# A metaformer block on 8 cores: expert weights folded on TensorE, w_out loaded late, and some of VectorE's last work given to other engines

## The chip, the cores and the metric

The kernel runs on all 8 cores of one Trainium2 chip. Each core takes 4 of the 32 images and holds its own copy of the weights; the cores exchange nothing. The metric is the device time of the slowest core in microseconds (us).

## The reference

Cut to what matters. `ln` is a layer norm without scale (eps 1e-6 in `_ln_c`, 1e-5 elsewhere), and x is [32, 64, 64, 128].

```python
qkv = ln(x) @ w_qkv                      # 4 heads of 32
q = softmax(q, over the head's 32) / sqrt(32)
k = softmax(k, over the image's 4096 tokens)
context = einsum('bnhd,bnhe->bhde', k, v / 4096)
out = (context applied to q) @ w_out + b_out
x = x + ln(out) * ln_scale
t = ln(x)
p = softmax(t @ router_w + router_b); top 2 of 8 experts, renormalised
x = x + sum over the two of p_i * (t @ expert_w[i] + expert_b[i])
```

## The kernel before

A core's 16,384 tokens are 32 groups (`m`) of 512 tokens, 8 groups to an image; a group is a tile of 128 partitions by 4 blocks (`T`) of 128 columns. The whole program is a software pipeline written out by hand. `run_slots` walks through slots `n`; in slot n the step `name` works on group n - LAG[name], and the order of the steps inside a slot is a string for each engine in the table `ORDER`, with one entry for each phase (`PHASES`: boot from slot 0, fill from 3, r8 to r14, main from 15, drain from 34, tail from 42). Each engine runs its list in order, and semaphores join them.

The steps that matter here, with their slot for group m:

- `st1` (m), `rlog`, `rexp`, `nmean` (m): VectorE's statistics of x and ScalarE's reciprocal deviations `rs`. `xn1` (m+1): GpSimd normalises the group (4 instructions, L699). `x1t`: TensorE transposes it (L359). `hi1` and `lo1`: ScalarE makes the f16 high half (L512), VectorE the low half (L893). `kt`, `ket`, `ctx` (m+2, m+3): keys and context.
- `x2t`, `hi2`, `lo2` (m+13): the same for the second norm. `hi2` is ScalarE's f16 copy `x2h` (L584); `lo2` is VectorE's `x2l = t1 - x2h` (L973). `rout` is the router's logits, and `top`, `topi`, `oh` pick the experts.
- `experts` (m+15): for each of the 4 blocks two PSUM banks (4 experts each), three f16 products a bank (L479 to L481). VectorE weighs the first bank of a block into `acc` (`weigh`, 4 instructions, L1012), ScalarE the second into `prod` (`prod`, L605). Up to group 19 the first bank of the last block is ScalarE's as well (`prod3`, L616); from `ALL_ON_DVE = 20` on VectorE has it.
- `pairs`, `ysum`, `sum3`, `y` (m+16): GpSimd adds the products up (L751, L759, L766, L775). Where `prod3` runs, `pairs` and `ysum` are a quarter wider and `sum3` is there.

At the start `prepare` gets the weights ready. VectorE's first call, `split_wq_centre_wo`, finds the largest element of `wq`, through TensorE, so that `wq` can be split into f16 halves, and between those steps it centres `w_out` and `b_out`. Its list in slot 0 has a wait for three loads:

```python
dve.wait_ge(S["wq_in"], 16)
v.tensor_reduce(wmax[:, 0:1], wq[:, :], op=ALU.max, ...)
dve.wait_ge(S["wo_in"], 16 * 3)          # wo, bo, ln_s
```

The expert weights get their last row folded into the others (the last input channel carries the bias, since a normalised token sums to zero): GpSimd subtracts a row that a DMA has broadcast to all partitions (`we_last`, 512 KB read, and `wr_last`) from `we` in four quarters in slots 2 to 4 (L676), each after a wait for all four loads (`w_in`). Then they are scaled on GpSimd (`raw`, slot 9, L682), copied to f16 on ScalarE (`high`, slot 10), and the rest is taken on GpSimd (`low`, slot 11).

Of the kernel before, what the change touches and what calls it, by code (L numbers as in the profile page):

```python
# [50 lines left out]
PREPARE = dict(rows=(5, 6, 7, 8), wo=1, fold=(2, 3, 3, 4), cast=5, largest=6, top=7, scale=8, raw=9, high=10, mix=9, low=11, use=12)  # L51

ALL_ON_DVE = 20
# [21 lines left out]
    "r9": dict(
        pe=("ket prepare kt cturn mixp x1t ctx q cv"),
        act=("kexp ke cnt qexp shrink rlog nmean rexp prepare cn hi1"),
        pool=("xn1 prepare"),
        dve=("st1.0 st1.1 kmax qsum bound lo1 mix rk qmax cm csum qsub prepare qr"),
    ),  # L80
    "r10": dict(
        pe=("x1t mixp ket kt ctx q cturn prepare qt cv"),
        act=("shrink prepare kexp hi1 ke qexp nmean rlog rexp cn cnt qtc"),
        pool=("prepare xn1 qn"),
        dve=("st1.0 prepare lo1 st1.1 kmax qsum csum qr rk bound mix qmax cm qsub"),
    ),
    "r11": dict(
        pe=("cv x1t q ket mixp kt o cturn prepare ctx qt"),
        act=("kexp hi1 qexp prepare ke cn rlog rexp qtc nmean cnt shrink"),
        pool=("xn1 qn prepare"),  # L90
        dve=("prepare st1.0 st1.1 lo1 cm qmax mix qsum qsub qr kmax st3.0 rk st3.1 bound csum"),
    ),
    "r12": dict(
        pe=("q qt prepare cturn o x1t mixp ket kt cv ctx"),
        act=("shrink qexp kexp qtc hi1 nmean ke rlog cnt prepare cn rexp"),
        pool=("qn xn1 prepare"),
        dve=("mix rk st1.0 x2.0 x2.1 x2.2 x2.3 qmax st2.0 st2.1 qsum cm st1.1 st3.0 st3.1 qr lo1 kmax prepare qsub bound "
            "csum"),
    ),
    "r13": dict(  # L100
        pe=("qt x1t q kt x2t o prepare rout ket cv ctx mixp cturn"),
        act=("cnt cn qexp prepare kexp qtc hi1 shrink hi2 ke rlog nmean rexp e2"),
        pool=("qn xn1 prepare xn2 gap"),
        dve=("x2.0 x2.1 x2.2 qsum x2.3 qr st1.0 qmax lo1 mix rk kmax lo2 st1.1 prepare st2.0 st2.1 top st3.0 st3.1 qsub "
            "bound topi csum oh cm"),
    ),
# [7 lines left out]
    "main": dict(
        pe=("qt experts.0.0 x1t experts.0.1 experts.1.0 q x2t mixp experts.1.1 experts.2.0 ket o rout ctx experts.2.1 kt "
            "experts.3.0 cturn experts.3.1 prepare cv"),
        act=("qtc hi1 kexp prod.0 e2p hi2 qexp prepare ke shrink prod.1 nmean rlog rexp cn prod.2 cnt e2 prod3 prod.3"),
# [6 lines left out]
        pe=("experts.0.0 prepare mixp qt experts.0.1 experts.1.0 ket q x2t experts.1.1 ctx experts.2.0 o cturn "  # L124
            "experts.2.1 rout experts.3.0 cv experts.3.1"),
        act=("kexp qtc e2p shrink ke prod.0 qexp prod.1 hi2 cn cnt rlog prod.2 nmean rexp prod3 prod.3 e2 prepare"),
        pool=("qn xn2 pairs ysum gb gc sum3 y gap prepare gate"),
        dve=("x2.0 weigh.0.0 x2.1 finish.0 weigh.0.1 mix x2.2 weigh.0.2 x2.3 weigh.0.3 weigh.1.0 st2.0 weigh.1.1 r2 qmax "
            "weigh.1.2 qsub st2.1 qsum weigh.1.3 csum finish.1 rk weigh.2.0 lo2 weigh.2.1 st3.0 st3.1 weigh.2.2 top "
            "weigh.2.3 weigh.3.0 qr cm weigh.3.1 prepare topi weigh.3.2 oh weigh.3.3"),  # L130
# [926 lines left out]
```

## Time and profile before

| | |
|---|---|
| time, median of 3 runs | 431.79 us (431.15 to 432.83) |
| the profiled execution's own time | 431.64 us |
| its span, slowest core (core 3) | 429.9 us (all cores 427.7 to 429.9) |
| busy: TensorE, VectorE, ScalarE, GpSimd | 390.2, 397.8, 333.4, 358.3 us |

The span runs from the first to the last instruction of the core; the execution's own time is 1.7 us longer. Busy time is a union of an engine's instructions; on VectorE and TensorE an instruction's own duration overlaps its successor's start, so the distance between two starts is what one costs in a dense stretch. Slots are found in the trace by VectorE's first weighing of a group: group 0's is at 89.19 us (slot 15), group 19's at 307.44 (slot 34), group 21's at 328.78 (slot 36), group 25's at 369.57 (slot 40), group 31's at 417.58 (slot 46).

### The profile page before, as it was taken

What the parts mean: (1) busy time and instruction counts of PE and PEld (TensorE: products, weight loads), DVE (VectorE), ACT (ScalarE), POOL (GpSimd) and SP (SyncE); (2) the same over time, 40 slices, a digit from 0 to 9 for tenths busy, and PEclk for the clock granted to TensorE, in tenths of its full rate; (3) what the DMA queues carried; (4) which work ended last, traced back from release to release, by engine and by line L of the source; (5) the groups of instructions that cost most, each with busy time, mean ns of one, the idle gap of its engine ahead of it and who ended that gap; (6) DMA issues with size and microseconds to landing.
All of it is one profiled execution on the core that took longest, in us unless ns stands there. A gap on an engine that the chain in (4) does not pass through costs nothing. (4 is left out here: it accounts for less than half of the span.)

```text
span 429.9 us, 10930 instructions; the slowest of 8 cores (427.7 to 429.9 us)
## 1 busy us (share of the span) xinstructions
PE 390.2 (91%) x2698; PEld 254.5 (59%) x2698; DVE 397.8 (93%) x1530; ACT 333.4 (78%) x1045; POOL 358.3 (83%) x568
## 2 busy tenths in 40 slices
PE   3479788789999999999999999999999999999883
PEld 3247666666666666666667666666665555544321
DVE  1669889999999999999999999999999999999987
ACT  1267756669998899999988999998887776777773
POOL 3188755549999899999998999998889888888973
...
GB/s 113 146 72 79 71 26 51 25 2 2 50 50 52 49 52 51 50 50 52 36 44 44 28 52 51 26 26 27 25 27 27 26 27 27 25 49 27 27 49 49
DMA packets 12369, 18.92 MB, mean 44 GB/s; under 512 B 1427, under 2 KB 4243, under 8 KB 12308
## 3 DMA queue, kind: packets, MB, share of 16 engines
...
q10 hardware_dynamic: 580, 0.40, 0.6%
...
## 5 line engine op out<-in xcount | busy, mean ns | idle before, releaser
L605 ACT ACTIVATE prod<-px,gate 128x128 f32<-128x128 f32 x512 | 149.8, 399 | 14.0 <-PE px L481 12.7
L1012 DVE SCALAR_TENSOR_TENSOR acc<-px,gate,acc 128x128 f32<-128x128 f32 x324 | 110.5, 341 | 1.4
L479 PE MATMUL px<-we_h,x2h 128*128 128x512 f16 x256 | 96.9, 378 | 5.6 <-DVE acc L1012 4.5
L481 PE MATMUL px<-we_h,x2l 128*128 128x512 f16 x256 | 97.0, 379 | 0.0
L480 PE MATMUL px<-we_l,x2h 128*128 128x512 f16 x256 | 96.9, 379 | 0.0
L751 POOL TENSOR_TENSOR prod<-prod 128x1280 f32<-128x1280 f32 (+1 forms) x31 | 84.0, 2710 | 4.8 <-ACT prod L605 4.7
L699 POOL TENSOR_SCALAR xn<-xa,nmean,rs 128x128 f32<-128x128 f32 x128 | 55.6, 449 | 18.9 <-ACT rs L565 16.8
L716 POOL TENSOR_SCALAR xn<-x,nmean,rs 128x128 f32<-128x128 f32 x128 | 55.4, 448 | 1.0 <-ACT rs L565 1.0
L441 PE MATMUL pq<-mix,qt 128*128 128x256 f32 x224 | 54.6, 387 | 0.3
L479 PEld LDWEIGHTS px<-we_h,x2h 128*128 128x128 f16 x256 | 24.8, 97 | 39.8 <-issue 30.8
L359 PE MATMUL t<-ident,xn 128*128 128x128 f32 x256 | 40.0, 280 | 9.1 <-POOL xn L699 8.6
L441 PEld LDWEIGHTS pq<-mix,qt 128*128 128x128 f32 x224 | 40.6, 190 | 8.7 <-issue 3.0
L759 POOL TENSOR_TENSOR prod<-prod 128x640 f32<-128x640 f32 (+1 forms) x31 | 45.0, 1451 | 0.7
L481 PEld LDWEIGHTS px<-we_h,x2l 128*128 128x128 f16 x256 | 24.9, 97 | 30.3
L775 POOL TENSOR_TENSOR acc<-acc,prod 128x512 f32<-128x512 f32 x31 | 39.3, 1267 | 3.1 <-DVE acc L1012 0.6
L1012 DVE SCALAR_TENSOR_TENSOR acc<-px,gate,x 128x128 f32<-128x128 f32 x108 | 37.2, 344 | 3.3 <-PE px L481 2.5
L706 POOL TENSOR_TENSOR qn<-qe,qr 128x512 f32<-128x512 f32 x32 | 33.5, 1047 | 7.4 <-DVE qr L918 7.4
L359 PEld LDWEIGHTS t<-ident,xn 128*128 128x128 f32 x256 | 29.8, 144 | 16.3 <-POOL xn L699 10.5
L404 PE MATMUL t<-xn,ke 128*128 128x129 f32 x256 | 36.9, 287 | 1.7 <-ACT ke L533 1.1
L404 PEld LDWEIGHTS t<-xn,ke 128*128 128x128 f32 x256 | 32.1, 195 | 4.0 <-ACT ke L533 3.8
L886 DVE SCALAR_TENSOR_TENSOR x<-pq,rs,xa 128x128 f32<-128x128 f32 x112 | 33.8, 339 | 0.0
L480 PEld LDWEIGHTS px<-we_l,x2h 128*128 128x128 f16 x256 | 24.9, 97 | 10.3
...
## 6 DMA issues: line engine op xcount, KB each, us to landing
xa<-in_x SPq DMA_DIRECT2D x32, 256.0 KB, 3.5
out<-acc SPq DMA_DIRECT2D x31, 256.0 KB, 2.3
...
```

The source lines that it names most:

```text
L359: last = nc.tensor.transpose(dst[:, tile_of(t)], src(t), ident[:, :])
L404: last = mm(ctx_ps(m), ke[:, m % 2, tile_of(t)], xn1[:, m % XN, t, :], start=(t == 0), stop=(t == T - 1))
L441: last = mm(attention_banks(m)[:, t * 2 * P:(t + 1) * 2 * P], qt[:, m % 2, tile_of(t)], mix[:, b % 2, :], start=True, stop=True)
L479: mm(bank, hi, we_h[:, w], start=True, stop=False)
L480: mm(bank, hi, we_l[:, w], start=False, stop=False)
L481: mm(bank, lo, we_h[:, w], start=False, stop=True).then_inc(S["exps" if half else "expv"], 1)
L605: last = af(prod[:, m % 2, e, tile_of(t)], unit_bank(m, 2 * t + 1)[:, e * P:(e + 1) * P], ACT.Copy, scale=gate[:, m % 2, t, HALF + e:HALF ...
L699: last = gp.tensor_scalar(xn1[:, m % XN, t, 0:P], xa[:, m % XA, tile_of(t)], nmean[:, n % 2, LN1 + t:LN1 + t + 1], rs[:, n % 2, LN1 + t:LN ...
L716: last = gp.tensor_scalar(xn2[:, m % 2, tile_of(t)], x2[:, m % X2, tile_of(t)], nmean[:, n % 2, LN2 + t:LN2 + t + 1], rs[:, n % 2, LN2 + t ...
L751: gp.tensor_tensor(prod[:, r, 0:2, groups], prod[:, r, 0:2, groups], prod[:, r, 2:4, groups], ALU.add).then_inc(S["pairs"], 1)
L759: gp.tensor_tensor(prod[:, r, 0, groups], prod[:, r, 0, groups], prod[:, r, 1, groups], ALU.add).then_inc(S["ysum"], 1)
L1012: v.scalar_tensor_tensor(out=a, in0=unit_bank(m, 2 * t)[:, e * P:(e + 1) * P], scalar=gate[:, m % 2, t, e:e + 1], in1=x2[:, m % X2, tile_o ...
```

## The change

**At the start.** The loads of `wo`, `bo` and `ln_s` leave ScalarE's queue, where they stood right behind `wq`, and go to SyncE's queue behind the first four groups and the expert weights. `we_last` and `wr_last` are no longer loaded; the biases `be` and `br` (4 KB and 32 B, one partition) are loaded early instead of late. VectorE's first call is `split_wq`, without the wait for `wo_in`; the means of `wo` and `bo` are taken in slot 5, and GpSimd does the centring and scaling (slots 5 and 8). The fold is now a product on TensorE with a constant matrix, plus a one-row product that adds the bias, into the PSUM bank pair `px[:, 0:1024]`, one quarter of 256 columns in each of slots 3 to 6. ScalarE takes both the f16 half and the scaled f32 copy from PSUM in slot 9; GpSimd no longer folds or scales, and takes the low half in slots 10 to 12.

**At the end.** From group 21 on `lo2` is ScalarE's: TensorE adds minus `x2h` to the bank that holds the transposed x2 (`sub2`, one product of 512 columns), and ScalarE copies the remainder to f16. Groups 24, 26, 28 and 30 get `prod3` back: their last block's first bank is weighed by ScalarE and summed by GpSimd. The order tables of all phases are written anew; in main they differ only by `sub2` and ScalarE's `lo2`, which do nothing before group 21.

The core of the diff:

```diff
-PREPARE = dict(rows=(5, 6, 7, 8), wo=1, fold=(2, 3, 3, 4), cast=5, largest=6, top=7, scale=8, raw=9, high=10, mix=9, low=11, use=12)
-ALL_ON_DVE = 20
+PREPARE = dict(rows=(1, 2, 3, 7), mean=5, centre=6, wo=8, fold=(3, 4, 5, 6), largest=7, top=8, scale=9, high=9, mix=9, free=10, low=(10, 11, 11, 12), use=12)
+FOUR_ON_DVE = (20, 21, 22, 23, 25, 27, 29, 31)
+REST_ON_ACT = {2: (21, 32)}
...
     "fill": dict(
-        pe=("kt ket prepare x1t cv mixp ctx cturn"),
+        pe=("prepare cv cturn mixp ket kt x1t ctx"),
...
             def prepare(n):
+                for k, at in enumerate(PREPARE["fold"]):
+                    if n == at:
+                        if k == 0:
+                            pe.wait_ge(S["foldm"], 2)
+                            pe.wait_ge(S["zeroed"], 3)
+                            pe.wait_ge(S["w_in"], 16 * 4)
+                            mm(folded_wr, fold[:, :], wr[:, :], start=True, stop=False)
+                            mm(folded_wr, last_row[:, :], br[:, :], start=False, stop=True)
+                        quarter = slice(k * 2 * P, (k + 1) * 2 * P)
+                        mm(folded_we[:, quarter], fold[:, :], we[:, quarter], start=True, stop=False)
+                        mm(folded_we[:, quarter], last_row[:, :], be[:, quarter], start=False, stop=True).then_inc(S["folded"], 1)
...
                 if n == PREPARE["high"]:
-                    act.wait_ge(S["escaled"], 3)
-                    act.wait_ge(S["eraw"], 2)
-                    nc.scalar.copy(we_h[:, :], we).then_inc(S["ehigh"], 1)
-                    nc.scalar.copy(wr_h[:, :], wr[:, :]).then_inc(S["ehigh"], 1)
+                    act.wait_ge(S["escaled"], 2)
+                    af(we_h[:, :], folded_we, ACT.Copy, scale=wscale[:, 1:2])
+                    af(wr_h[:, :], folded_wr, ACT.Copy, scale=wscale[:, 2:3])
+                    af(we, folded_we, ACT.Copy, scale=wscale[:, 1:2])
+                    af(wr[:, :], folded_wr, ACT.Copy, scale=wscale[:, 2:3]).then_inc(S["ehigh"], 1)
...
+            def remain_x2(m):
+                if not rest_on_act(2, m):
+                    return
+                pe.wait_ge(S["hi2"], m + 1)
+                if rests_before(2, m) == 0:
+                    pe.wait_ge(S["minus"], 1)
+                mm(t1[:, :], minus_i[:, :], x2h[:, m % 4, :], start=False, stop=True, skip_group_check=True).then_inc(S["sub2"], 1)
...
+            def rest2(m):
+                if not rest_on_act(2, m):
+                    return
+                act.wait_ge(S["sub2"], rests_before(2, m) + 1)
+                nc.scalar.copy(x2l[0:P - 1, m % 4, :], t1[0:P - 1, :]).then_inc(S["lo2"], 1)
```

**VectorE from its first statistics on.** Before, between the largest element of `wq` (`wmax`) and that of all rows (`row_max`):

```order
L860 BN_STATS st<-xa 128x6 x2
L791 TENSOR_REDUCE wmax<-wq 128x1
L793 TENSOR_REDUCE mean_w<-wo 128x1
L794 TENSOR_REDUCE mean_w<-bo 128x1
L796 TENSOR_REDUCE row_max<-px 1x1
L798 TENSOR_SCALAR mean_w<-mean_w 128x2
L800 TENSOR_SCALAR wgmax<-px 128x1
L802 RECIPROCAL wscale<-wgmax 128x1
L803 TENSOR_SCALAR sigma<-wgmax 128x1
L804 TENSOR_SCALAR sigma<-wgmax 128x1
L806 TENSOR_SCALAR wo<-wo,mean_w 128x128
L807 TENSOR_SCALAR bo<-bo,mean_w 128x128
```

Now:

```order
L901 BN_STATS st<-xa 128x6 x2
L845 TENSOR_REDUCE wmax<-wq 128x1
L847 TENSOR_REDUCE row_max<-px 1x1
L849 TENSOR_SCALAR wgmax<-px 128x1
L851 RECIPROCAL wscale<-wgmax 128x1
L852 TENSOR_SCALAR sigma<-wgmax 128x1
L853 TENSOR_SCALAR sigma<-wgmax 128x1
L855 SCALAR_TENSOR_TENSOR wq_l<-wq,wscale,wq_h 128x256
L901 BN_STATS st<-xa 128x6 x2
```

The two means stood ahead of `row_max`, and the centring of `wo` and `bo` ahead of `wq_l`; now neither stands in slot 0.

**TensorE in slots 3 and 4 of the fill** (`px<-ident,ket` is `ket`, `t<-ident,xn` is `x1t`, `t<-xn,ke` is `ctx`). Before:

```order
L390 MATMUL pq<-x1h,wq_h 128x512
L391 MATMUL pq<-x1h,wq_l 128x512
L392 MATMUL pq<-x1l,wq_h 128x512
L359 MATMUL px<-ident,ket 128x128 x4
L359 MATMUL t<-ident,xn 128x128 x4
L404 MATMUL t<-xn,ke 128x129 x4
L390 MATMUL pk<-x1h,wq_h 128x512
L391 MATMUL pk<-x1h,wq_l 128x512
L392 MATMUL pk<-x1l,wq_h 128x512
L359 MATMUL px<-ident,ket 128x128 x4
```

Now, from `x1t` of slot 2 on (`pq<-wr,fold` to `px<-be,last_row` are the fold):

```order
L376 MATMUL t<-ident,xn 128x128 x4
L521 MATMUL pq<-wr,fold 128x8
L522 MATMUL pq<-br,last_row 128x8
L524 MATMUL px<-prod,fold 128x256
L525 MATMUL px<-be,last_row 128x256
L376 MATMUL px<-ident,ket 128x128 x4
L413 MATMUL pq<-x1h,wq_h 128x512
L414 MATMUL pq<-x1h,wq_l 128x512
L415 MATMUL pq<-x1l,wq_h 128x512
L376 MATMUL t<-ident,xn 128x128 x4
L427 MATMUL t<-xn,ke 128x129 x4
L524 MATMUL px<-prod,fold 128x256
```

The fold stands first in each slot, ahead of `ket`, `kt` and the `x1t` that the next statistics wait for.

**GpSimd in slot 40**, where it sums group 24. Before:

```order
L741 TENSOR_TENSOR gate<-oh,r 128x32
L706 TENSOR_TENSOR qn<-qe,qr 128x512
L716 TENSOR_SCALAR xn<-x,nmean,rs 128x128 x4
L751 TENSOR_TENSOR prod<-prod 128x2x512
L759 TENSOR_TENSOR prod<-prod 128x512
L728 TENSOR_TENSOR oh<-oh,e 128x4x8
L733 TENSOR_TENSOR oh<-oh 128x4x8
L775 TENSOR_TENSOR acc<-acc,prod 128x512
```

Now:

```order
L775 TENSOR_TENSOR gap<-top 128x4
L758 TENSOR_TENSOR qn<-qe,qr 128x512
L768 TENSOR_SCALAR xn<-x,nmean,rs 128x128 x4
L803 TENSOR_TENSOR prod<-prod 128x1280
L780 TENSOR_TENSOR oh<-oh,e 128x4x8
L811 TENSOR_TENSOR prod<-prod 128x640
L785 TENSOR_TENSOR oh<-oh 128x4x8
L818 TENSOR_TENSOR acc<-prod,x 128x128
L793 TENSOR_TENSOR gate<-oh,r 128x32
L827 TENSOR_TENSOR acc<-acc,prod 128x512
```

Both sums are a quarter wider, the sum of the last block (`acc<-prod,x`) has come in, and the gate follows it.

## Rows read from the trace of the kernel before

**Rows 1.** Busy us by stretch: PE, PEld, DVE, ACT, POOL; then PEclk, DMA share, GB/s.

```profile
0.00:40.63 40.63, 24.54 (x129) 17.16 (x130) 22.24 (x60) 18.38 (x50) 21.48 (x59) 0.83 0.48 108
40.63:63.10 22.47, 18.94 (x146) 15.18 (x146) 18.79 (x48) 13.91 (x33) 16.07 (x28) 0.92 0.20 47
63.10:307.44 244.34, 239.04 (x1752) 164.20 (x1751) 240.27 (x941) 212.40 (x667) 221.13 (x347) 1.00 0.14 39
307.44:328.78 21.34, 20.64 (x147) 13.15 (x146) 20.99 (x86) 17.73 (x61) 18.17 (x24) 1.00 0.07 26
328.78:369.57 40.79, 38.04 (x259) 21.59 (x257) 40.60 (x173) 29.19 (x98) 33.81 (x49) 1.00 0.08 28
369.57:417.58 48.01, 43.82 (x256) 21.47 (x253) 45.62 (x205) 36.72 (x128) 42.74 (x61) 1.00 0.08 30
```

**Rows 2.** Timeline of the start: start us, us, engine, line, operation, [idle before].

```profile
11.40 0.29 DVE L793 TENSOR_REDUCE mean_w<-wo 128x1 f32<-128x128 f32 x1 [6.11 <-DMA ln_s<-in_L_conv_ln_scale]
...
11.80 0.27 DVE L796 TENSOR_REDUCE row_max<-px 1x1 f32<-1x128 f32 x1
...
18.85 0.30 ACT L565 ACTIVATE rs<-lnv,ln_xs 128x4 f32<-128x4 f32 x1
...
22.35 0.73 POOL L676 TENSOR_TENSOR prod<-prod 128x256 f32<-128x256 f32 x1 [4.61 <-DMA wr_last<-in_L_ffn_router_w]
...
23.06 1.73 POOL L699 TENSOR_SCALAR xn<-xa,nmean,rs 128x128 f32<-128x128 f32 x4
```

**Rows 3.** DMA issued between 4.0 and 4.5 us: KB, us to landing.

```profile
xa<-in_x SPq DMA_DIRECT2D x1, 256.0 KB, 8.2
```

**Rows 4.** Timeline of one slot of the fill.

```profile
28.22 0.66 PE L359 MATMUL t<-ident,xn 128*128 128x128 f32 x4
...
28.91 0.59 ACT L512 CAST x1h<-t 128x512 f16<-128x512 f32 x1
...
29.40 0.30 ACT L565 ACTIVATE rs<-lnv,ln_xs 128x4 f32<-128x4 f32 x1
...
29.80 1.73 POOL L699 TENSOR_SCALAR xn<-xa,nmean,rs 128x128 f32<-128x128 f32 x4 [0.78 <-ACT rs L565]
```

**Rows 5.** Busy us of one slot of the fill, columns as in Rows 1.

```profile
26.43:29.80 3.37, 2.82 (x19) 2.06 (x19) 2.60 (x7) 2.62 (x8) 2.59 (x6) 1.00 0.23 67
```

**Rows 6.** Timeline of slots 9 and 10.

```profile
43.88 3.64 POOL L682 TENSOR_SCALAR prod<-prod,wscale 128x256 f32<-128x256 f32 x4
...
49.57 0.66 PE L359 MATMUL t<-ident,xn 128*128 128x128 f32 x4 [1.92 <-POOL xn L699]
```

**Rows 7.** Timeline of TensorE in slot 36, columns as in Rows 2.

```profile
343.39 1.97 PE L441 MATMUL pq<-mix,qt 128*128 128x256 f32 x8
```

**Rows 8.** Timeline of VectorE in slot 36.

```profile
344.33 0.35 DVE L1012 SCALAR_TENSOR_TENSOR acc<-px,gate,x 128x128 f32<-128x128 f32 x1
...
344.59 0.69 DVE L973 TENSOR_TENSOR x2l<-t,x2h 127x512 f16<-127x512 f32 x1
...
345.19 0.35 DVE L1012 SCALAR_TENSOR_TENSOR acc<-px,gate,acc 128x128 f32<-128x128 f32 x1
```

**Rows 9.** Groups by form from 280 us: names, shapes, xcount | busy us, mean ns.

```profile
L751 POOL TENSOR_TENSOR prod<-prod 128x1024 f32<-128x1024 f32 x11 | 25.9, 2358 | 2.2 <-ACT prod L605 2.2
...
L751 POOL TENSOR_TENSOR prod<-prod 128x1280 f32<-128x1280 f32 x4 | 11.6, 2903 | 2.6 <-ACT prod L605 2.6
...
L759 POOL TENSOR_TENSOR prod<-prod 128x512 f32<-128x512 f32 x11 | 14.0, 1271 | 0.6
...
L759 POOL TENSOR_TENSOR prod<-prod 128x640 f32<-128x640 f32 x4 | 6.2, 1548 | 0.2
...
L766 POOL TENSOR_TENSOR acc<-prod,x 128x128 f32<-128x128 f32 x5 | 2.3, 458 | 0.0
```

**Rows 10.** Timeline of VectorE in the last slot.

```profile
422.22 1.58 DVE L1023 TENSOR_TENSOR prod<-prod 128x512 f32<-128x512 f32 x1
...
426.06 0.68 DVE L1023 TENSOR_TENSOR prod<-prod 128x512 f32<-128x512 f32 x1
```

More of the change, by code:

```diff
@@ L74 @@
+        act=("kexp ke rlog nmean hi1 prepare shrink cnt cn rexp"),
+        pool=("xn1 prepare"),
+        dve=("st1.0 st1.1 prepare mix rk kmax qmax bound qsub csum cm lo1"),
     ),
     "r9": dict(
[L76 to L79, printed above, removed]
+        pe=("cturn ket prepare mixp cv kt x1t q ctx"),
@@ L80 @@
+        act=("cn shrink kexp qexp nmean rlog hi1 rexp ke cnt prepare"),
+        pool=("prepare xn1"),
+        dve=("st1.0 rk st1.1 prepare qmax kmax qsub bound cm lo1 qsum csum mix qr"),
     ),
     "r10": dict(
[L82 to L85, printed above, removed]
+        pe=("q x1t ket kt ctx qt cturn prepare mixp cv"),
@@ L86 @@
+        act=("shrink kexp hi1 ke rlog qexp rexp nmean cn cnt qtc prepare"),
+        pool=("xn1 qn prepare"),
+        dve=("st1.0 lo1 st1.1 qmax mix kmax csum rk qsum bound cm qr qsub prepare"),
     ),
     "r11": dict(
[L88 to L91, printed above, removed]
+        pe=("x1t kt q mixp cturn ket o ctx qt cv prepare"),
@@ L92 @@
+        act=("cn kexp hi1 qexp shrink prepare ke rlog cnt nmean rexp qtc"),
+        pool=("xn1 prepare qn"),
+        dve=("st1.0 lo1 cm prepare qmax mix rk qsum st1.1 qr kmax bound st3.0 st3.1 qsub csum"),
     ),
     "r12": dict(
[L94 to L98, printed above, removed]
+        pe=("q mixp cv cturn qt ket x1t o kt ctx prepare"),
@@ L99 @@
+        act=("kexp qexp shrink qtc ke prepare cn hi1 nmean rlog cnt rexp"),
+        pool=("prepare qn xn1"),
+        dve=("rk st1.0 x2.0 x2.1 qmax x2.2 x2.3 prepare st1.1 st2.0 qsum st2.1 qr mix lo1 st3.0 st3.1 qsub cm kmax csum "
+            "bound"),
     ),
     "r13": dict(
[L101 to L105, printed above, removed]
+        pe=("qt q mixp kt x1t prepare cturn x2t o cv ket sub2 rout ctx"),
@@ L123 @@
     "drain": dict(
[L124 to L130, printed above, removed]
+        pe=("experts.0.0 mixp prepare qt experts.0.1 experts.1.0 q ket x2t experts.1.1 experts.2.0 sub2 ctx o experts.2.1 "
+            "cturn experts.3.0 rout experts.3.1 cv"),
@@ L140 @@
+        pool=("xn2 pairs prepare gb ysum gc sum3 gate y gap"),
+        dve=("x2.0 weigh.0.0 weigh.0.1 weigh.0.2 weigh.0.3 weigh.1.0 weigh.1.1 weigh.1.2 x2.1 weigh.1.3 x2.2 x2.3 prepare "
+            "weigh.2.0 r2 st2.0 weigh.2.1 st2.1 lo2 weigh.2.2 weigh.2.3 st3.0 st3.1 weigh.3.0 top weigh.3.1 topi "
+            "weigh.3.2 finish.0 weigh.3.3 finish.1 oh"),
     ),
@@ L747, in sum_pairs @@
                     return
[L748 removed]
+                r, groups = m % 2, slice(0, (T + 1 if m not in FOUR_ON_DVE else T) * P)
                 pool.wait_ge(S["prod"], m * T + T)
```

216 lines of the change are left out of this document (115 added, 101 removed).

## The prediction

> **What bounds the kernel now.** I first read the busy times stretch by stretch [rows 1]. From 63 to 307 us VectorE and TensorE are both full (240.3 and 239.0 of 244.3 us) and GpSimd nearly so (221.1): no engine can give anything there, and the change leaves that stretch's order alone. The two ends differ. Up to 40.63 us, where slot 8 begins, VectorE is busy 22.2 us: 18.4 us are lost. From there to 63.10 it loses another 3.7. From 328.78 to 369.57 (slots 36 to 39) VectorE is busy 40.6 of 40.8 us while TensorE has 38.0, GpSimd 33.8 and ScalarE 29.2: VectorE alone is the limit. From 369.57 to 417.58 (slots 40 to 45) it has 45.6 of 48.0, GpSimd 42.7, TensorE 43.8, ScalarE 36.7.
>
> Then I read the timeline of the start for what the lost time waits for [rows 2]. VectorE stands 6.11 us before the mean of `wo`, until `ln_s` lands, and `row_max`, which the split of `wq` and every later step need, starts only at 11.80. The second group's load, issued at about 4.2 us, takes 8.2 us to land [rows 3]. GpSimd stands 4.61 us until `wr_last` lands, folds a quarter at 22.35, and normalises group 2 from 23.06, although its `rs` was ready at 18.85 + 0.30 = 19.15. Between these waits the fill runs with a fixed loop of one slot [rows 4]: `xn1` (1.73) feeds `x1t` (0.66), that `hi1` (0.59), behind which `rs` (0.30) is queued on ScalarE, which frees the next `xn1`. The `xn1` at 29.80 ends at 31.53, 3.31 us after the `x1t` at 28.22 began; with the handover a slot takes 3.37 us, with TensorE busy 2.82 of it [rows 5]. A last wait: the scaling on GpSimd (`raw`, 3.64 us at 43.88) stands ahead of `xn1`, and TensorE idles 1.92 us for it [rows 6].
>
> **The start, step by step.** (1) Without the wait for `ln_s`, `row_max` needs only the largest element of `wq`, whose reduction began at the end of the first statistics. `row_max` followed 0.40 us after the first mean and could have stood where the 6.11 us wait began (11.40 - 6.11 = 5.29) plus about 0.65 for TensorE's transposition (nearest row: an `x1t`, 0.66): 5.95 instead of 11.80, so 5.85 us. This needs group 1's load, not the 12.4 us of before, by about 8 us. It came behind the two broadcast reads on the other queue; with these gone I expect about 3 us instead of 8.2 (an estimate; bounds 2.5, as if alone, and 8.2, as if nothing helped, and then step 1 is worth 1). (2) GpSimd's wait for the weights goes: 23.06 - 19.15 = 3.9 us. (3) In slot 2 `kt` now stands ahead of `x1t`: minus 0.6. So group 2 is normalised 5.85 + 3.9 - 0.6 = 9.15 us earlier. (4) The fold is on TensorE, first in slots 3 to 6. An f32 product of 256 columns costs 0.49 us (four in 1.97 us [rows 7]); two a slot are 1.0 us. Hidden fully it costs 0, in a row 1.0; a slot of 3.37 has 0.55 free, so I take the rest, 0.4, and four slots cost 1.5 (bounds 0 and 4). At the half clock it costs more: a rival. Ahead of the first fold is a wait for `we`, `wr`, `be`, `br`, and behind it on TensorE `ket`, `kt`, `x1t`. The last of the old loads ended just before 22.35 [rows 2]; half of its bytes are gone and nothing else stands ahead, so I put the landing at 12 us, when TensorE arrives there (bounds 10 and 16; at 16 it costs 3). Then 7.65 us are left at slot 7. `wo`, `bo`, `ln_s` and the load of group 4 now land last; group 4 is due at about 18 us, so up to 1 us may be lost in slot 4, of which I take 0.2: 7.45. (5) With `raw` gone the 1.92 us stall goes. ScalarE gets two copies of 1,024 columns more than one (bounded by twice its 512-column copy, 0.59 [rows 4]: 1.2 us), at the end of slot 9, where `hi1` of slot 10 waits behind: I take 0.8 of it. Net 1.1. The 1.9 us of centring leave VectorE at a time when it idles, so they count in (1) alone; GpSimd takes them, where the folds (4 times 0.73) went away. Start: 7.45 + 1.1 = 8.5 us, bounds 4 and 11.
>
> **From 63 to 307 us:** the same work, only earlier: 0.
>
> **The end, step by step.** `lo2` is 0.60 us of VectorE (344.59 to 345.19), a weighing 0.26 (344.33 to 344.59) [rows 8]. Eleven `lo2` are 6.6 us, sixteen weighings (four in each of slots 39, 41, 43, 45) 4.1: 10.7 us leave VectorE. If it stayed the only limit, that would be the gain. It does not. TensorE gets one product of 512 f16 columns a slot; no row isolates its cost, the nearest is one instruction of [rows 7], 0.25. GpSimd gets, for each of groups 24, 26, 28, 30, 2.90 - 2.36 = 0.54 for `pairs`, 1.55 - 1.27 = 0.28 for `ysum` and 0.46 for `sum3` [rows 9]: 1.28 us, in slots 40, 42, 44, 46. ScalarE gets 0.6 a slot and four products more where VectorE lost them, and had 11 of 48 us free.
> Slots 34, 35: TensorE 20.6 of 21.3 us, so of the 1.2 us VectorE loses I take 0.6. Slots 36 to 38: VectorE 10.2 - 0.6 = 9.6, TensorE 38.0 / 4 + 0.25 = 9.75 at most, since its busy time holds some waiting: 0.5 each, 1.5. Slot 39: VectorE is down 1.6, TensorE sets about 9.4: 0.8. Slots 40 to 45: GpSimd 42.7 + 3 x 1.28 = 46.5 us, against 48.0 now and VectorE's 45.6 - 3.0 - 3.1 = 39.5: GpSimd is the limit, and it leaves 1.5, of which I take 0.5, since wide sums alternate with narrow ones and slots can't be averaged fully. The last slot: 0. End: 3.4 us, bounds 0 (each slot's slowest engine decides alone) and 8.
>
> The last slot has one question of its own. The same `pairs` form took VectorE 1.58 us while GpSimd was summing and 0.68 later [rows 10]. GpSimd's group 30 now lasts 1.28 us longer, and `finish.0` stands later too; the overlap can stay or go, so 0, bounds -0.9 and +0.9. The Trainium skill (SBUF — State Buffer, Who interferes with whom) says that a VectorE instruction with two SBUF inputs and a GpSimd instruction that reads SBUF exclude each other for a whole instruction; the 1.58 beside the 0.68 agrees, and by that rule alone work moved to GpSimd could cost 0.9 us here and nothing in slots 34 to 45, where VectorE's `weigh` has one input in PSUM.
>
> **Sum.** 8.5 + 3.4 = 11.9 us. The profiled execution's time is 431.64, its median 431.79, so the forecast is 431.6 - 11.9 = 419.7 us. What a measurement of this kernel can tell from no change is about 0.5%, 2.2 us.
>
> **Rivals.** *GpSimd takes the end back* (0.17): if slots 40, 42, 44 each wait for their wider sums, 3.8 us return and the end gives nothing; 431.6 - 8.5 = 423.1. For it: GpSimd is busy 42.7 of 48 already. Against: the narrow slots between have room.
> *The start gives half* (0.14): a late landing of the weights or of group 4, or TensorE bound by the fold at full clock: 431.6 - 4.5 - 3.4 = 423.7.
> *VectorE was the only limit* (0.11): TensorE's busy time in slots 36 to 39 is mostly waits for VectorE, so the end gives 7 and the start 10.5: 414.1.
> *Nothing shows* (0.04): the early waits are only replaced, since the loads land when they did, and the end as in the first rival: 430.5.
> *Slower* (0.03): TensorE's granted clock averages 0.83 up to 40.63 us [rows 1]. If it is at 1.2 GHz when the fold comes, a fill slot's TensorE work, 2.82 + 1.0 at 2.4 GHz, becomes 7.6 us against 3.37: 4.2 us lost a slot. Against it stand 10.0 us of the start (9.15 - 0.2 + 1.1) and 3.4 of the end, so it decides from the fourth slot on, and with five the time is 431.6 + 21.0 - 13.4 = 439.2. Against: TensorE now works from 6 us on with short gaps, where it stood idle for 6.2 us, and the old fill's slot at 26.43 us had the full clock [rows 5].
>
> **How the numbers follow.** The forecast has 0.51, its own range 416 to 422.5. The first three rivals lie at 423.1, 423.7 and 414.1; 415 to 425 holds the forecast's case and most of the first two, and leaves out about half of the third, 0.04 and 0.03 and the flanks: 8 in 10. Faster by over 0.5%, below 429.6: 0.93. Within: 0.04. Slower: 0.03.
>
> **What would show it.** Right: VectorE's `row_max` at about 6 us; group 2 normalised by 14 to 15 us; slot 15's first weighing at about 80.7 instead of 89.19; 218.25 us from there to slot 34's as before; slots 36 to 38 at 9.6 to 9.8 us each; GpSimd, not VectorE, the densest engine of slots 40 to 45. Wrong: a long wait of TensorE ahead of the first fold; a PEclk of 0.5 through the fill; a VectorE wait for group 4's load; slots 40 to 45 together longer than 48.0 us. The most likely error is the size of steps 1 and 4 and how far the last engines overlap.

## The result, and the profile after

The changed kernel takes 428.7 us (428.61 and 428.77) against 432.1 for the kernel before on the same chip: a ratio of 0.9924, 95% interval 0.9894 to 0.9953. It is 3.4 us faster, not 11.9. Two more of its executions, in which the cores of a die had a lower clock, are left out, as are all such executions of the runs below. The profiled execution took 428.61, its slowest core, core 0, a span of 426.4.

I cut each span in three, at the first weighing of slot 15 and at that of slot 34: start, main stretch, end. On the slowest cores:

| us | start | main | end | span |
|---|---|---|---|---|
| before, core 3 | 89.19 | 218.25 | 122.46 | 429.90 |
| after, core 0 | 86.19 | 218.11 | 122.06 | 426.36 |
| difference | -3.00 | -0.14 | -0.40 | -3.54 |

The mean over the eight cores is 88.57 before and 84.62 after for the start, 122.39 and 122.11 for the end. So the start gave 4.0 us on the average core and 3.0 on the slowest.

The start of the changed kernel, VectorE's timeline (start us, us, engine, line, operation, in brackets the idle time before it):

```profile
6.32 0.28 DVE L847 TENSOR_REDUCE row_max<-px 1x1 f32<-1x128 f32 x1 [0.36 <-PE px L361]
```

GpSimd's timeline of the same stretch:

```profile
14.21 1.75 POOL L751 TENSOR_SCALAR xn<-xa,nmean,rs 128x128 f32<-128x128 f32 x4 [2.42 <-ACT rs L606]
...
20.64 1.75 POOL L751 TENSOR_SCALAR xn<-xa,nmean,rs 128x128 f32<-128x128 f32 x4 [3.76 <-ACT rs L606]
25.58 0.45 POOL L751 TENSOR_SCALAR xn<-xa,nmean,rs 128x128 f32<-128x128 f32 x1 [3.20 <-ACT rs L606]
```

`row_max` comes at 6.32 instead of 11.80, group 2 is normalised at 14.21 instead of 23.06 [rows 2]: the first three steps came true. But groups 3 and 4 follow after 6.43 and 4.94 us, where the old loop took 3.37 [rows 5]. TensorE's timeline shows what stands there:

```profile
13.15 0.56 PE L521 MATMUL pq<-wr,fold 128*128 128x8 f32 x2 [0.20 <-DMA br<-in_L_ffn_router_b]
...
14.17 1.22 PE L524 MATMUL px<-prod,fold 128*128 128x256 f32 x2
15.32 1.22 PE L525 MATMUL px<-be,last_row 1*128 1x256 f32 x2
16.47 1.11 PE L376 MATMUL px<-ident,ket 128*128 128x128 f32 x4
...
18.66 1.06 PE L376 MATMUL t<-ident,xn 128*128 128x128 f32 x4
```

The wait for the weights is 0.20 us (`br`, the router's bias, lands last). The same four transpositions that took 0.66 us in the old fill [rows 4] take 1.11 and 1.06: this is the engine at 1.2 GHz. The busy us by stretch say so too (columns as in Rows 1; the first row runs to `xn1` of group 7, the next two are fill slots 3 and 4, from one group's `xn1` to the next's, then slots 34 and 35, 36 to 39, 40 to 45, and the last):

```profile
0.00:36.42 36.42, 30.05 (x146) 21.37 (x146) 19.70 (x53) 17.32 (x49) 21.08 (x59) 0.81 0.47 101
...
14.21:20.64 6.43, 6.43 (x22) 4.32 (x22) 1.94 (x6) 2.51 (x8) 2.67 (x7) 0.50 0.54 127
20.64:25.58 4.94, 4.94 (x28) 3.64 (x28) 2.56 (x7) 2.51 (x8) 1.74 (x4) 0.82 0.18 53
...
304.30:325.44 21.14, 20.59 (x149) 13.29 (x148) 19.60 (x85) 18.72 (x63) 17.80 (x23) 1.00 0.08 28
325.44:363.96 38.52, 36.63 (x260) 22.06 (x257) 37.73 (x165) 30.77 (x99) 33.01 (x48) 1.00 0.08 29
363.96:413.44 49.48, 44.75 (x261) 22.56 (x261) 41.62 (x187) 42.17 (x148) 46.77 (x66) 1.00 0.08 28
413.44:426.36 12.92, 5.14 (x21) 1.77 (x21) 9.39 (x22) 5.53 (x20) 6.14 (x4) 0.82 0.17 61
```

Against [rows 1] slots 34 and 35 gained 0.2 us, slots 36 to 39 gained 2.27, slots 40 to 45 lost 1.47, and the last lost 0.6 (12.32 before, 429.90 - 417.58). In slot 40 GpSimd has no gap at all and in slot 42 one of 0.43 us (slots 40, 41 and 42):

```profile
363.96:373.85 9.89, 9.20 (x55) 5.33 (x56) 8.71 (x41) 9.10 (x32) 9.89 (x15) 1.00 0.06 24
373.85:382.84 8.99, 8.41 (x53) 4.72 (x51) 7.44 (x35) 6.79 (x24) 7.73 (x13) 1.00 0.10 35
382.84:392.65 9.81, 8.45 (x50) 4.62 (x51) 8.44 (x40) 8.15 (x29) 9.38 (x15) 1.00 0.07 28
```

So I had two theories to test: the start of the slowest core lost about 4 us to TensorE's clock in its first fold slots (rival: the fold's work or its place), and the end's gain went to GpSimd through the four moved banks (rival: VectorE is the only limit).

### The profile page after: what moved, and what is told of

It is laid out like the page before. It is cut to its first block, busy times and chain, and to the rows that moved or that the text cites. A ratio compares the mean times of both kernels' runs of the same rounds, so it can differ in the third digit from the quotient of the medians.

```text
span 426.4 us, 10997 instructions; the slowest of 8 cores (423.6 to 426.4 us)
## 1 busy us (share of the span) xinstructions
PE 395.1 (93%) x2729; PEld 260.0 (61%) x2729; DVE 388.2 (91%) x1499; ACT 341.3 (80%) x1074; POOL 360.2 (84%) x572
## 4 chain that ended last, share of the span: by engine, by line
PE 67%; DVE 12%; issue 7%; ACT 7%; POOL 3%; DMA 2%; SPq 1%; DVEq 0%; ACTq 0%; POOLq 0%
PE pq L464 10%; PE px L510 10%; PE px L512 9%; PE px L511 9%; PE t L376 7%; PE t L427 5%; DVE acc L1057 4%; ACT prod L652 3%; PE t L382 2%; DVE st L901 1%; PE pk L413 1%; PE pq L399 1%; PE pq L401 1%; PE pq L400 1%; PE pk L415 1%
## 5 line engine op out<-in xcount | busy, mean ns | idle before, releaser
L1057 DVE SCALAR_TENSOR_TENSOR acc<-px,gate,acc 128x128 f32<-128x128 f32 x312 | 105.5, 338 | 1.8
L803 POOL TENSOR_TENSOR prod<-prod 128x1280 f32<-128x1280 f32 (+1 forms) x31 | 86.2, 2779 | 4.6 <-ACT prod L652 4.6
L811 POOL TENSOR_TENSOR prod<-prod 128x640 f32<-128x640 f32 (+1 forms) x31 | 46.0, 1483 | 0.1
L1057 DVE SCALAR_TENSOR_TENSOR acc<-px,gate,x 128x128 f32<-128x128 f32 x104 | 35.5, 341 | 7.4 <-PE px L512 6.8
L927 DVE SCALAR_TENSOR_TENSOR x<-pq,rs,xa 128x128 f32<-128x128 f32 x112 | 32.9, 339 | 0.0
L901 DVE BATCH_NORM_STATS2 st<-xa 128x6 f32<-128x256 f32 x64 | 26.0, 418 | 3.7 <-DMA xa<-in_x 3.6
L557 ACT ACTIVATE qe<-qe,zero_col,sigma 128x512 f32<-128x512 f32 x32 | 29.0, 906 | 0.0
```

The source lines that it names most:

```text
L803: gp.tensor_tensor(prod[:, r, 0:2, groups], prod[:, r, 0:2, groups], prod[:, r, 2:4, groups], ALU.add).then_inc(S["pairs"], 1)
L811: gp.tensor_tensor(prod[:, r, 0, groups], prod[:, r, 0, groups], prod[:, r, 1, groups], ALU.add).then_inc(S["ysum"], 1)
L1057: v.scalar_tensor_tensor(out=a, in0=unit_bank(m, 2 * t)[:, e * P:(e + 1) * P], scalar=gate[:, m % 2, t, e:e + 1], in1=x2[:, m % X2, tile_o ...
```

## The experiments

Each time is a median, with the ratio to the kernel before on the same chip. "Start" and "end" are means over eight cores, cut as above; the main stretch was 217.9 to 218.1 in every kernel. The intervals of the ratios leave a difference between two of these runs uncertain by about 1 us; where it is small, the traces decide.

### The two halves apart

*e1_start_only* is the changed kernel with the end of before:

```diff
-FOUR_ON_DVE = (20, 21, 22, 23, 25, 27, 29, 31)
-REST_ON_ACT = {2: (21, 32)}
+FOUR_ON_DVE = tuple(range(20, 32))
+REST_ON_ACT = {2: (32, 32)}
```

and the orders "main", "drain" and "tail" of the kernel before.

> The changed kernel with its end put back: the instruction orders of the main, drain and tail slots are those of before, x2's low half is VectorE's in every group, and VectorE does all four banks of groups 20 to 31. What is left of the change is the start. Theory A (my reading of the two traces: the start gives about 4 us, the end nearly nothing): 427.5 to 428.5, first weighing of group 0 at 83.5 to 86, and 122 to 122.5 from the main stretch's end to the end of the span. Theory B (the prediction's sum: start 8.5, end 3.4): the trace after has already shown the start's part short, so by B this kernel would stand some 3 us above the changed kernel, at about 431.5.

Measured: 428.49, ratio 0.9930 (0.9912 to 0.9947); start 84.89, end 123.04.

*e2_end_only* is the kernel before with `FOUR_ON_DVE`, `REST_ON_ACT`, `sub2` and the three orders of after.

> The kernel before with only the change's end: the orders of the main, drain and tail slots, x2's low half by TensorE and ScalarE from group 21 on, and the last bank of groups 24, 26, 28 and 30 on ScalarE and GpSimd. Theory A (GpSimd takes in slots 40 to 45 what VectorE gives up in slots 36 to 39): 431 to 432, slots 36 to 38 at 9.7 to 9.8 us instead of 10.2, slots 40 to 45 together at 49 to 50 instead of 48.0. Theory B (the prediction: the end gives 3.4): 428.2 to 428.8.

Measured: 430.96, ratio 0.9987 (0.9972 to 1.0002); start 88.17, end 122.29. Its stretches of slots 36 to 39, of 40 to 45, and the last, on core 3:

```profile
327.09:365.81 38.72, 36.65 (x260) 22.07 (x258) 37.79 (x165) 30.80 (x100) 32.94 (x48) 1.00 0.08 29
365.81:415.25 49.44, 44.87 (x261) 22.59 (x261) 41.54 (x187) 41.84 (x147) 46.65 (x66) 1.00 0.08 28
415.25:428.42 13.17, 5.14 (x21) 1.77 (x21) 9.40 (x22) 5.51 (x20) 6.15 (x4) 0.81 0.16 60
```

The start alone is worth all that the change brings; the end alone can't be told from nothing, with the same gain and loss inside it. The old end costs 0.6 us more behind the new start (123.04 against 122.39), over half of it in slot 36; the cause is open.

### The end: who takes it back

*e3_rest_only*, the changed kernel with one line:

```diff
-FOUR_ON_DVE = (20, 21, 22, 23, 25, 27, 29, 31)
+FOUR_ON_DVE = tuple(range(20, 32))
```

> The changed kernel, but VectorE keeps the last bank of all twelve groups 20 to 31; x2's low half stays with TensorE and ScalarE from group 21 on. Theory A (GpSimd sets slots 40, 42 and 46 through the four moved banks): these slots get shorter by about 0.9, 1.3 and 0.6 us, slots 40, 42 and 44 are then set by VectorE, the slots of the even groups 24 to 30 near 8.8 to 9.1, and the total is 0.5 to 2 us below the changed kernel. Theory B (VectorE is the only limit, so each bank it keeps costs its four weighings): four times four weighings of 0.28 us less what stood idle, 2 to 4 us slower than the changed kernel.

Measured: 426.53, ratio 0.9885 (0.9867 to 0.9902), 2.2 us below the changed kernel; end 120.73, 1.4 shorter. The rest of the 2.2 is no effect of this line: the slowest core's start came at 85.45 instead of 86.19, with the same work in it. Slots 40, 41, 42, then 40 to 45 and the last, on core 3:

```profile
363.88:373.34 9.46, 8.67 (x56) 5.00 (x55) 8.73 (x41) 8.02 (x27) 8.34 (x13) 1.00 0.07 28
373.34:382.81 9.47, 8.40 (x54) 4.75 (x53) 8.20 (x39) 7.15 (x25) 8.02 (x14) 1.00 0.09 31
382.81:391.84 9.03, 8.27 (x50) 4.65 (x51) 8.44 (x40) 6.64 (x24) 7.80 (x13) 1.00 0.08 29
363.88:413.03 49.15, 44.02 (x261) 22.27 (x259) 44.64 (x200) 38.56 (x133) 42.76 (x62) 1.00 0.08 29
413.03:424.52 11.49, 5.17 (x21) 1.72 (x21) 8.42 (x22) 5.06 (x18) 4.89 (x3) 0.83 0.18 66
```

Theory B misses: nothing got slower. Theory A has the direction, but not the balance. GpSimd is relieved of 4.0 us (46.8 to 42.8), and its slots do get shorter: slot 40 by 0.43, slot 42 by 0.78, the last by 1.4. But slots 39, 41 and 43, in which VectorE has its weighings back, get longer by 0.3 to 0.5 each, and 39 to 45 together are what they were: 9.27 + 49.48 = 58.8 with the banks moved, 9.74 + 49.15 = 58.9 without. What the banks of 24, 26 and 28 gain in one slot they cost in the next; the gain that stays is in the last slot.

*e7_group30* moves three banks and leaves the fourth:

```diff
-FOUR_ON_DVE = (20, 21, 22, 23, 25, 27, 29, 31)
+FOUR_ON_DVE = (20, 21, 22, 23, 25, 27, 29, 30, 31)
```

> The changed kernel, but group 30's last bank is VectorE's too, so that three groups (24, 26, 28) are moved. Theory A (group 30's products and sums on GpSimd run beside VectorE's last sums and stretch them): the stretch from group 31's first weighing to the end comes down from 12.9 to 11.5 us, slot 45 stays near 6.5, the total is 1.0 to 1.4 us below the changed kernel. Theory B (the last slot's length is that of VectorE's own chain and the copy of x2's low half on ScalarE): the last stretch stays at 12.3 or more and slot 45 grows by the four weighings kept, up to 1.1 us.

Measured: 426.47, ratio 0.9886 (0.9860 to 0.9911); end 120.65, the last slot 11.56 us: all that *e3_rest_only* gave, as Theory A had it. The two timelines of VectorE in the last slot, both of core 0, say why. First the changed kernel's:

```profile
413.44 0.35 DVE L1057 SCALAR_TENSOR_TENSOR acc<-px,gate,x 128x128 f32<-128x128 f32 x1 [1.74 <-PE px L512]
...
419.72 1.74 DVE L1068 TENSOR_TENSOR prod<-prod 128x512 f32<-128x512 f32 x1
...
422.56 0.68 DVE L1068 TENSOR_TENSOR prod<-prod 128x512 f32<-128x512 f32 x1
```

then that of this run:

```profile
418.22 0.68 DVE L1068 TENSOR_TENSOR prod<-prod 128x512 f32<-128x512 f32 x1
...
420.00 0.68 DVE L1068 TENSOR_TENSOR prod<-prod 128x512 f32<-128x512 f32 x1
```

and GpSimd's of the changed kernel:

```profile
414.48 2.89 POOL L803 TENSOR_TENSOR prod<-prod 128x1280 f32<-128x1280 f32 x1 [1.65 <-ACT prod L652]
417.44 1.54 POOL L811 TENSOR_TENSOR prod<-prod 128x640 f32<-128x640 f32 x1
419.06 0.45 POOL L818 TENSOR_TENSOR acc<-prod,x 128x128 f32<-128x128 f32 x1
419.65 1.26 POOL L827 TENSOR_TENSOR acc<-acc,prod 128x512 f32<-128x512 f32 x1
```

With group 30's bank moved, GpSimd's last sum runs from 419.65 to 420.91, and VectorE's first sum beside it takes 1.74 us instead of 0.68: 1.06 us. Without it GpSimd's last sum has ended (418.01) before VectorE's first begins (418.22). The other 0.4 lies ahead of it: from the slot's first weighing to that sum it is 6.28 us (419.72 - 413.44) instead of 5.88 (418.22 - 412.34), behind the bank's four products on ScalarE (1.16 us at 412.21). The Trainium skill (SBUF — State Buffer, Who interferes with whom) says that a VectorE instruction with two inputs in SBUF contends with a GpSimd instruction that reads SBUF; the 1.74 and the 0.68 agree.

*e10_rest_short* and *e11_all* stand on the best version by then (e6_clock_rest, below) and give `x2`'s low half back to VectorE from group 27 on, in the orders of after:

```diff
-REST_ON_ACT = {2: (21, 32)}
+REST_ON_ACT = {2: (21, 27)}
```

> The best run so far, with x2's low half by TensorE and ScalarE for groups 21 to 26 alone (slots 34 to 39) and VectorE's again from group 27 on. With the move in all groups slots 40 to 42 take 9.46, 9.46 and 9.03 us with no engine over 8.8 busy, against 9.05, 8.79 and 8.50 before. Theory A (in the drain the moved low half lengthens a chain through TensorE and ScalarE where VectorE was not the limit): slots 40 to 42 come down to 26.3 to 27 us together, total 1 to 1.6 us lower. Theory B (the new instruction order of the drain is what costs it): slots 40 to 42 stay within 0.3 us, or get longer by the 0.6 us a slot that VectorE takes back.

Measured: 430.57, ratio 0.9981 (0.9966 to 0.9997), 7 us slower than e6_clock_rest; end 127.58. Slots 40 and 41 on core 0:

```profile
360.01:373.02 13.01, 10.14 (x55) 5.97 (x54) 9.40 (x42) 7.62 (x26) 8.33 (x13) 0.87 0.06 21
373.02:384.35 11.33, 8.20 (x53) 4.64 (x52) 8.88 (x41) 6.66 (x24) 8.05 (x14) 1.00 0.07 25
```

VectorE's timeline in slot 40:

```profile
362.78 0.69 DVE L1029 TENSOR_TENSOR x2l<-t,x2h 127x512 f16<-127x512 f32 x1 [1.40 <-ACT x2h L636]
363.39 0.34 DVE L1068 SCALAR_TENSOR_TENSOR acc<-px,gate,acc 128x128 f32<-128x128 f32 x1
...
369.37 0.76 DVE L912 BATCH_NORM_STATS2 st<-pq 128x6 f32<-128x256 f32 x2 [1.48 <-PE pq L473]
```

In the changed order `lo2` is VectorE's seventh step. While it is ScalarE's, VectorE passes it; given back, it holds VectorE 1.40 us for ScalarE's `x2h`, the weighings queue behind it, and TensorE stands 2.37 us for them. Then TensorE's clock falls too: the eight instructions that took 1.97 us in [rows 7] take 3.15.

```profile
366.18 3.15 PE L473 MATMUL pq<-mix,qt 128*128 128x256 f32 x8
```

Core 0's slot 41 has the same stall at the full clock and takes 11.33; on core 7 that slot has a granted clock of 0.87 and takes 13.01. Against 9.46 in *e3_rest_only* the stall costs 1.9 us a slot, and the clock 1.7 more where it falls. So Theory B, and harder than it said: this order belongs to this division of work.

> Both edits together. Theory A: both gains add, total 420.5 to 421.5. Theory B: the total stays at 423 to 423.5.

Measured: 429.75, ratio 0.9972 (0.9950 to 0.9994); the same stall, no addition.

*e12_late* gives slots 40 and 41 both the work and the order of the kernel before (with the idle work and the order of slots 8 and 9 from below):

```diff
-REST_ON_ACT = {2: (21, 32)}
+REST_ON_ACT = {2: (21, 22, 23, 24, 25, 26, 29, 30, 31)}
...
-(34, 'drain'), (42, 'tail')
+(34, 'drain'), (40, 'late'), (42, 'tail')
```

> The run with idle work, all four banks on VectorE and the bound first, and in slots 40 and 41 (x2's low half of groups 27 and 28) both the work and the instruction order of the kernel before; TensorE and ScalarE keep the low half of groups 21 to 26 and 29 to 31. In the run with the move cut short, slot 40 took 13.0 us: VectorE met the low half early in its order and stood 1.40 us for ScalarE's rounding of x2, while the order of the kernel before has the low half in the middle of the slot. Theory A (the move is worth it only where VectorE is the limit, and an order fits one division of work): slots 40 and 41 take 9.0 and 8.8 us instead of 9.46 each, and the total is 0.8 to 1.2 us below the same kernel with the move in all groups, 421.5 to 423. Theory B (slots 40 and 41 are set by what slot 39 leaves behind): 18.5 us or more for the two, no gain.

Measured: 421.96, ratio 0.9775 (0.9763 to 0.9788): 9.8 us faster than before, the best of all. End 119.92. Slots 40 and 41 on core 4:

```profile
360.11:369.16 9.05, 8.56 (x55) 4.84 (x54) 9.03 (x43) 7.13 (x25) 8.59 (x14) 1.00 0.09 31
369.16:378.20 9.04, 8.29 (x53) 4.61 (x51) 8.39 (x40) 6.49 (x24) 7.77 (x13) 1.00 0.08 31
```

The two take 18.1 us instead of 18.9, and the end is 0.8 shorter than in e9_bound_first (120.75), as Theory A had it. So of the 1.47 us that slots 40 to 45 lost, 0.8 lies with order and low half in slots 40 and 41. In slot 40 VectorE is full again (9.03 of 9.05) and the slot is still shorter than the 9.46 with a relieved VectorE. Order and work changed together here, so the 0.8 can't be given to one of them.

### The start: the clock

*e4_clock* adds work that nothing reads ahead of the first fold:

```diff
-WARM_UP = 8
+WARM_UP = 9
+IDLE_WORK = (2, 0)
+IDLE_WORK_K = 3
...
+                if m < 2:
+                    for _ in range(IDLE_WORK[m]):
+                        mm(px[:, 1024:1024 + P], ident[:, :], ones[:, :], start=True, stop=True)
```

> The changed kernel with work on TensorE that nothing reads: two products of 128 columns ahead of the first turn of group 0 and three ahead of its first k projection, and nine instead of eight ahead of the start, so that TensorE is busier before the first fold. Theory A (the first fold slots take 6.4 and 4.9 us because the granted clock is at 1.2 GHz in them): if the clock stays at 2.4 GHz slots 3 and 4 come down to 3.6 to 3.9 us and the total is about 4 us below the changed kernel; if the clock still falls, no change. Theory B (the fold's four products and their place ahead of the turn and the projection cost this at either clock): slots 3 and 4 stay above 4.5 us at a granted clock near 1.0.

Measured: 426.55 (426.49 to 428.13), ratio 0.9883 (0.9862 to 0.9904). The eight cores of the profiled execution, 428.13, split by themselves: on cores 0, 6 and 7 the clock held, on the others not. The fold on TensorE of core 0:

```profile
12.96 0.70 PE L532 MATMUL px<-prod,fold 128*128 128x256 f32 x2
13.59 0.69 PE L533 MATMUL px<-be,last_row 1*128 1x256 f32 x2
```

and of core 5, in the same execution:

```profile
13.40 0.56 PE L529 MATMUL pq<-wr,fold 128*128 128x8 f32 x2 [1.16 <-DMA br<-in_L_ffn_router_b]
...
14.42 1.22 PE L532 MATMUL px<-prod,fold 128*128 128x256 f32 x2
15.57 1.22 PE L533 MATMUL px<-be,last_row 1*128 1x256 f32 x2
```

From there group 3 is normalised at 17.20 on core 0 and at 20.89 on core 5, slot 3 having taken 3.36 and 7.40 us, and the starts are 81.21 and 86.20. The time is that of the slowest core, so the gain shows only in part: 2.1 us by the medians, 0.5 in this execution. Where the clock held, the next wait came up on some cores: on core 6 VectorE stood 2.08 us for group 4's load, and slot 4 took 4.85 us.

*e5_clock_more* fills the gaps that the five cores still had:

```diff
-IDLE_WORK = (2, 0)
-IDLE_WORK_K = 3
+IDLE_WORK = (3, 2)
+IDLE_WORK_K = 5
+IDLE_WORK_FOLD = 3
```

> As the run with idle work, with more of it in the gaps that were left (three products ahead of group 0's turn, five ahead of its k projection, two ahead of group 1's turn, three ahead of the first fold). In that run three cores of eight (0, 6, 7) had the fold's products at 0.69 us for two and fill slot 3 at 3.36, five had them at 1.22 and slot 3 at 6.7 to 7.4; the five stand still for 0.79 and 1.16 us ahead of the fold. Theory A (the clock is what the first fold slots cost): all eight cores have 0.69 us, the first weighing of group 0 comes at 81 to 82.5 on all, and the total is 3 to 4 us below the changed kernel. Theory B (the three cores had another cause, such as an earlier load): the added 2 to 3 us of products delay the start and the first weighing comes at 84 to 87 on most.

Measured: 425.09, ratio 0.9843 (0.9808 to 0.9877), 3.6 us below the changed kernel. All eight cores have the fold's pairs at 0.70 and 0.69, and the starts are 81.09 to 83.07, mean 82.06. From 5 to 10 us TensorE of core 0 is busy 4.63 us, against 1.88 in the changed kernel. Up to group 8's `xn1` (group 7's is at 32.82), and slots 3 to 5, on core 0:

```profile
0.00:36.46 36.46, 32.64 (x203) 26.02 (x204) 22.43 (x60) 19.68 (x55) 24.16 (x66) 1.00 0.43 111
14.66:18.36 3.70, 3.70 (x24) 2.71 (x24) 1.94 (x6) 2.51 (x8) 2.67 (x6) 1.00 0.28 86
18.36:21.99 3.63, 3.63 (x24) 2.65 (x24) 2.48 (x7) 2.52 (x8) 1.75 (x5) 1.00 0.29 69
21.99:25.61 3.62, 3.62 (x24) 2.64 (x24) 2.91 (x9) 2.51 (x8) 1.74 (x5) 1.00 0.32 77
```

*e8_fold_last* is the rival, the fold behind the slot's other work:

```diff
-        pe=("prepare cv cturn mixp ket kt x1t ctx"),
+        pe=("cv cturn mixp ket kt x1t ctx prepare"),
```

> The changed kernel with the fold behind the other work of a fill slot on TensorE instead of ahead of it. Theory A (the clock): the work ahead of the fold is still at 1.2 GHz, so slots 3 and 4 together still take 8 us or more, and the first weighing of group 0 stays within 1.5 us of the changed kernel. Theory B (the fold's place ahead of the turn of group 2 is what delays group 3): slots 3 and 4 come to 3.4 to 4 us each, and the total is 3 to 4 us below the changed kernel.

Measured: 430.25, ratio 0.9946 (0.9921 to 0.9972), not the 3 to 4 us gain of Theory B: 1.6 us above the changed kernel by the medians, with intervals that overlap; start 85.16. On core 2:

```profile
14.63 1.12 PE L376 MATMUL px<-ident,ket 128*128 128x128 f32 x4 [1.87 <-ACT ket L562]
...
20.28 1.22 PE L524 MATMUL px<-prod,fold 128*128 128x256 f32 x2
...
27.34 0.72 PE L524 MATMUL px<-prod,fold 128*128 128x256 f32 x2
```

The transposition ahead of the fold is already slow (1.12), and on core 2 slots 3 and 4 take 4.79 and 7.95 us; on core 0 they are 4.78 and 5.36. From group 2's `xn1` to group 7's the mean over the cores is 21.1 us, against 20.9 in the changed kernel. So the place changes little on average; the clock had fallen before it, as Theory A said. On core 2 it fell for longer, and its first weighing came at 88.28 instead of 84.86, more than the 1.5 us that Theory A allowed.

*e6_clock_rest* joins the idle work of e5_clock_more and the one line of e3_rest_only.

> The same idle work and VectorE keeping the last bank of all groups 20 to 31. Theory A (the two losses are independent: clock at the start, GpSimd at the end): both gains add, start as in the run with more idle work and 120.7 us from the main stretch's end to the end of the span, the total about 5 to 6 us below the changed kernel, near 423. Theory B (the start's gain is taken back by a later stretch): under 4 us.

Measured: 423.42, ratio 0.9814 (0.9789 to 0.9839), 5.3 us below the changed kernel; start 82.47, end 120.78, each within 0.4 us of the run with that edit alone. The two losses are independent and add.

*e9_bound_first* is e6_clock_rest with VectorE's order changed in slots 8 and 9:

```diff
-dve=("st1.0 st1.1 prepare mix rk kmax qmax bound qsub csum cm lo1"),
+dve=("st1.0 st1.1 prepare mix rk kmax bound qmax qsub csum cm lo1"),
...
-dve=("st1.0 rk st1.1 prepare qmax kmax qsub bound cm lo1 qsum csum mix qr"),
+dve=("st1.0 rk st1.1 prepare kmax bound qmax qsub cm lo1 qsum csum mix qr"),
```

> The best run so far (idle work at the start, VectorE with all four banks of groups 20 to 31), with VectorE's order in slots 8 and 9 changed so that the k maximum and the bound stand ahead of the q maximum. In the changed kernel slots 7 and 8 run 5.1 us each from one split to the next instead of 3.9, with VectorE 0.79 and 1.25 us idle ahead of the q maximum and TensorE 1.07 us idle ahead of the turn that waits for the k exponentials. Theory A (that order is where the missing 1.6 us of the start went): first weighing of group 0 at 80.5 to 81.5 instead of 82 to 83, total 1 to 2 us lower. Theory B (the slots are long through ScalarE's four scaling copies and the chain behind them, or what is gained there is waited for again by slot 14): no change within 0.4 us.

Measured: 423.68, ratio 0.9823 (0.9790 to 0.9857), not to be told from e6_clock_rest; start 81.79. From group 7's `xn1` to the first weighing it is 49.3 to 49.5 us on all cores, instead of 49.6 to 49.8 on six cores of e6_clock_rest (50.6 and 51.0 on the others): 0.3 us, a fifth of what Theory A gave it.

## Why the prediction was wrong

The mechanism behind each edit was read rightly at the start's first steps and in slots 36 to 39. The sum failed at four terms.

- **Steps 1 to 3** were right: group 2 is normalised 8.85 us earlier, predicted 9.15. VectorE did not wait for group 4's load, and TensorE waited 0.20 us for the weights.
- **Step 4 failed**, and with it most of the forecast. From group 2's `xn1` to group 7's the kernel before took 17.0 us, the changed one 22.2 (36.42 - 14.21): 5.2 lost where I took 1.7. With the clock held it is 18.2 (32.82 - 14.66 in e5_clock_more): the fold costs 1.1 at 2.4 GHz, within what I gave it (1.5), and the clock 4.1. This is the slowest core; over the eight the stretch grew by 3.2 (17.8 to 20.9), and it is 18.1 on seven of them with the clock held, so the clock cost 2.8 on average. I had this mechanism as the "slower" rival at 0.03, at 4.2 us a slot (7.6 instead of 3.37), deciding from four slots on. What happened is one slot at 1.2 GHz, 6.43 us, 3.1 more than 3.37, and a part of the next, 4.1 us in all for the clock, and the rest of the gain kept the total below before. That the mechanism could come in part, inside my likeliest case, was not in the range. I argued against it with a slot at 26.43 us that had the full clock [rows 5]; the fold comes at 13 to 16 us, behind small products with gaps between them, and for that place [rows 1] had only an average of 0.83. The trace of the kernel before, cut finer, shows 1.2 GHz just there (core 3, a stretch and one set of four transpositions in it):

```profile
10.00:22.00 12.00, 5.46 (x16) 2.65 (x16) 7.05 (x25) 3.62 (x11) 1.94 (x4) 0.50 0.74 153
...
17.80 1.11 PE L359 MATMUL t<-ident,xn 128*128 128x128 f32 x4 [4.05 <-POOL xn L699]
```

The first two sets of transpositions of each of its eight cores, at 8.9 to 18.2 us, took 1.11 or 1.12 us. There the engines stood for loads as well (6.11 and 4.61 us [rows 2]), so the time did not show what the clock cost; with the loads out of the way it did. My other argument, that TensorE would work from 6 us on with short gaps, failed too: it was busy 1.88 of the 5 us from 5 to 10.
- **Step 5 failed**: from group 7's `xn1` to the first weighing it was 49.09 us (89.19 - 40.10) and is 49.77 (86.19 - 36.42): 0.7 lost where I took 1.1 as won. It is no matter of the clock, since six cores of e5_clock_more have 49.6 to 49.8 too. The gain came in two places: from group 8's `xn1` to group 9's it is 4.58 us instead of 5.63, and from 10's to 11's 9.60 instead of 11.51. But 7 to 8 takes 3.64 instead of 2.06, 9 to 10 6.59 instead of 5.14, and 11 to 12 6.16 instead of 5.14. The order of the bound in slots 8 and 9 explains 0.3 of the 1.8; the rest is open. No run took away ScalarE's four scaling copies.
- **Main stretch** right: 0.1.
- **Slots 34 and 35** gave 0.2, not 0.6. **Slots 36 to 39** gave 2.27; predicted 1.5 + 0.8 = 2.3.
- **Slots 40 to 45 failed**: 1.47 lost instead of 0.5 won. I took GpSimd as the one limit there, and the 1.5 us that its sum of busy time left free as time the stretch could give. The runs show three parts. The banks of 24, 26 and 28 cost 0.4 in slots 40 to 45, which slot 39 had gained (9.27 instead of 9.74), so they are worth nothing either way. The new order with the moved low half costs 0.8 in slots 40 and 41. The last 0.3 lie from slot 42 on, where slot 42 still takes 9.02 us in e12_late instead of 8.50; no run separates order and work there.
- **The last slot failed**: 0.6 lost where I took 0, within the bound of 0.9 that I gave. The overlap of VectorE's sum with GpSimd's was named. It stood in the trace of before (1.58 us [rows 10]), and group 30's later sums kept it (1.74). Without group 30's bank the same order gives 0.8 us (11.56 instead of 12.32), so this one bank costs 1.4.

Added up on the two cores: start 8.85 - 5.2 - 0.7 = 3.0, end 0.2 + 2.27 - 1.47 - 0.6 = 0.4. The rival "GpSimd takes the end back" had the right size for the end (0 instead of 3.4) by a mechanism that the runs show in slots 40, 42 and the last, and that leaves a net loss only in the last.
